# A decoder layer with experts: three job tables in place of two, and the first five jobs between the stages of the last tiles

## The diff under test

A table of 9 jobs over the first 8 tiles is put ahead (`first_table`, `first_jobs`); the second table now spans 12 tiles and gives the next 8 jobs, less what the first gave (`given`, `given_next`, `given_lane`); the last gives 22. The order of work of every engine from tile 11 on is written anew. TensorE runs jobs 0 to 4 in one PSUM bank (gate, up and down of a job in the same bank, one job after another) among the stages of tiles 14 and 15; the 14 matrix products on dummy data (`keep_warm`) of that stretch go. The copies of `y` for jobs 13 to 16 move from VectorE or the loop to ScalarE.

```diff
+FIRST = 9
+FIRST_TILES = 8
+NARROW = 5
-EARLY = 13
-EARLY_TILES = 10
-EARLY_LANES = 16
+EARLY = 17
+EARLY_TILES = 12
+EARLY_LANES = 32
...
+        def gu_bank(j):
+            return gu_ps[0 if j < NARROW else j % 3]
+        def y_bank(j):
+            return gu_ps[0][:, 0:D] if j < NARROW else y_ps[j % 2]
...
+        def listed(j):
+            if j < FIRST:
+                return first_jobs, EARLY_LANES, 0, FIRST
+            if j < EARLY:
+                return early, EARLY_LANES, FIRST, EARLY
+            return table, LANES, EARLY, JOBS
...
                 if j == 0:
+                    sp.wait_ge(first_ready, 1)
+                    sp.wait_ge(scattered[0], FIRST_SENT[0])
+                    sp.wait_ge(scattered[1], FIRST_SENT[1])
+                if j == FIRST:
                     sp.wait_ge(early_ready, 1)
...
             def gate_up(j):
                 if j == 0:
                     after(pe, x1_ready, NT - 1)
-                elif j < 3:
+                elif j < NARROW:
+                    after(pe, y_ready, j - 1)
+                elif j < NARROW + 3 and j % 3 == 0:
+                    after(pe, y_ready, NARROW - 1)
+                elif j < NARROW + 3:
                     after(pe, tanh_ready, NT - 1)
...
             project_o(14)
+            turn_first_table()
             count_early()
...
             project_o(15)
-            keep_warm(4, ko_bank)
+            turn_g(0)
+            gate_up(0)
+            turn_g(1)
             turn_xn(13)
             cross_attend(14)
             route(13)
+            down(0)
+            turn_g(2)
             turn_xq(15)
-            keep_warm(4, ko_bank)
             turn_a(14)
+            gate_up(1)
             cross_scores(15)
             cross_project(14)
+            down(1)
+            turn_g(3)
+            gate_up(2)
+            cross_attend(15)
+            down(2)
             turn_early_table()
-            keep_warm(6, ko_bank)
-            cross_attend(15)
             turn_xn(14)
+            gate_up(3)
             pe.wait_ge(early_ready, 1)
             rank(12)
             turn_a(15)
             route(14)
+            down(3)
+            turn_g(4)
             cross_project(15)
-            turn_g(0)
-            gate_up(0)
+            turn_g(5)
+            gate_up(4)
+            gate_up(5)
             turn_xn(15)
-            turn_g(1)
             route(15)
-            gate_up(1)
-            turn_g(2)
-            down(0)
-            turn_g(3)
-            gate_up(2)
+            down(4)
+            down(5)
             rank(14)
...
(GpSimd)
             fill_rows(10)
-            scatter(8, 0)
+            line(12)
             scatter(10, 0)
-            x2_power(14)
-            line(13)
-            fill_rows(12)
             scatter(10, 3)
             scatter(10, 1)
+            x2_power(14)
+            fill_rows(12)
+            send(0)
+            send(1)
+            send(2)
+            scatter(10, 2)
             x2_power(15)
-            scatter(10, 2)
             scatter(12, 1)
...
-FULL = 15
-EARLY_SENT = (192, 128)
+FULL = 19
+BY_ACT = 13
+FIRST_SENT = (128, 128)
+EARLY_SENT = (192, 192)
```

More of the change, by code:

```diff
@@ L340, in decoder_layer @@
         early = sb("early", [1, 2 * EARLY_LANES], I32)
+        first_jobs = sb("first_jobs", [1, 2 * EARLY_LANES], I32)
+        given = sb("given", [P, E + 1])
+        given_next = sb("given_next", [P, E])
+        given_lane = sb("given_lane", [P, 1])
+        spread = sb("spread", [P, E])
         taken = sb("taken", [P, E + 1])
@@ L439, in look_up @@
             def look_up(j):
-                n = min(LOOK, (EARLY if j < EARLY else JOBS) - j)
-                tab, lo = (early, j) if j < EARLY else (table, j - EARLY)
+                tab, _, start, stop = listed(j)
+                n, lo = min(LOOK, stop - j), j - start
                 _, s = nc.values_load_multi_w_load_instructions(
@@ L490, in _ @@
             load_job(15)
+            load_job(16)
+            load_job(17)
+            load_job(18)
+            load_job(19)
             for i in range(FULL, JOBS - 1):
@@ L745, in rank, with count_first @@
                 ins.then_inc(rank_done, 2)
+            def count_first():
+                after(pe, total_ready, FIRST_TILES - 1)
+                after(pe, x2_ready, FIRST_TILES + 2)
+                after(pe, logit_ready, FIRST_TILES + 1)
+                mm(early_count_ps, ones_b, total_b[:, 0], stop=False)
+                mm(early_count_ps, ones_b, total_b[:, 1], start=False)
             def keep_warm(n, dst):
@@ L772, in step @@
                     project_q(i + 1)
+                if i == FIRST_TILES + 5:
+                    count_first()
                 if pair_at(i, 5):
@@ L800, in count_early, with turn_first_table @@
             def count_early():
-                after(pe, total_ready, EARLY_TILES - 1)
+                after(pe, total_ready, EARLY_TILES - 3)
                 after(pe, x2_ready, 12)
                 after(pe, logit_ready, 11)
+                after(pe, both_ready, EARLY_TILES - 1)
+                pe.wait_ge(first_step, 1)
                 mm(early_count_ps, ones_b, total_b[:, 0], stop=False)
-                mm(early_count_ps, ones_b, total_b[:, 1], start=False)
+                mm(early_count_ps, ones_b, total_b[:, 1], start=False, stop=False)
+                mm(early_count_ps, ones_b, both_b[:, 0], start=False, stop=False)
+                mm(early_count_ps, ones_b, both_b[:, 1], start=False)
+            def turn_first_table():
+                pe.wait_ge(first_step, TABLE_STEPS)
+                after(pe, oT_ready, NT - 2)
+                for c in range(2):
+                    ins = mm(first_table_ps[:, c * EARLY_LANES:(c + 1) * EARLY_LANES],
+                             jval[:, c:c + 1], ident[:, 0:EARLY_LANES])
+                ins.then_inc(first_done, 1)
             def turn_early_table():
-                pe.wait_ge(early_step, TABLE_STEPS)
+                pe.wait_ge(early_step, TABLE_STEPS + 1)
                 after(pe, x2_ready, 14)
@@ L832, in expert @@
             def expert(j):
-                where = (early[0:1, EARLY_LANES + j:EARLY_LANES + j + 1] if j < EARLY
-                         else table[0:1, LANES + j - EARLY:LANES + j - EARLY + 1])
+                tab, lanes, start, _ = listed(j)
+                where = tab[0:1, lanes + j - start:lanes + j - start + 1]
                 return nc.values_load(
@@ L913, in _ @@
             route(14)
+            down(3)
+            turn_g(4)
             cross_project(15)
-            turn_g(0)
-            gate_up(0)
+            turn_g(5)
+            gate_up(4)
+            gate_up(5)
             turn_xn(15)
-            turn_g(1)
             route(15)
-            gate_up(1)
-            turn_g(2)
-            down(0)
-            turn_g(3)
-            gate_up(2)
+            down(4)
+            down(5)
             rank(14)
-            turn_g(4)
-            gate_up(3)
+            turn_g(6)
             count_rows()
[L929 to L933, removed]
             turn_g(7)
-            down(2)
             gate_up(6)
-            down(3)
             turn_g(8)
@@ L940, in _ @@
             gate_up(8)
-            down(4)
             turn_g(9)
-            down(5)
-            turn_table()
             down(6)
+            down(7)
             turn_g(10)
@@ L949, in _ @@
             gate_up(10)
-            down(7)
             down(8)
@@ L953, in _ @@
             gate_up(11)
+            down(9)
+            turn_g(13)
+            turn_table()
             gate_up(12)
-            turn_g(13)
-            down(9)
-            down(10)
             turn_g(14)
@@ L961, in _ @@
             gate_up(14)
+            down(10)
+            gate_up(15)
+            turn_g(16)
             down(11)
             down(12)
+            gate_up(16)
+            turn_g(17)
+            down(13)
+            down(14)
+            turn_g(18)
+            gate_up(17)
+            down(15)
+            turn_g(19)
+            gate_up(18)
+            down(16)
             for i in range(FULL, JOBS + 2):
@@ L1114, in take_y @@
                 act.wait_ge(y_out[k], 16 * (j // RING))
-                if j == FULL - 2:
+                if j == BY_ACT:
                     after(act, y_ready, j - 1)
-                copy(y_sb[k][:, :], y_ps[j % 2]).then_inc(y_ready, 1)
+                copy(y_sb[k][:, :], y_bank(j)).then_inc(y_ready, 1)
             turn_xn(11)
+            evacuate_q(15)
+            evacuate_v(14)
+            router_exp(11)
             evacuate_k(15)
-            evacuate_q(15)
-            router_exp(11)
-            evacuate_v(14)
+            gates(15)
             turn_p(14)
-            gates(15)
-            carry(11)
             turn_a(12)
@@ L1137, in _ @@
             cross_tanh(14)
+            turn_g(0)
             cross_exp(14)
+            gate(0)
+            turn_xn(13)
+            turn_g(1)
             router_exp(12)
```

(361 more changed lines are left out.)

78 lines of the change are left out of this document (25 added, 53 removed).

## What the kernel has to compute

```python
x = x + self_attention(layernorm(x))
x = x + cross_attention(layernorm(x), ctx, ctx, mask)
xf = layernorm(x, gamma, beta).reshape(2048, 128)
probs = softmax(clip(xf @ router_w.T))
topk_p, topk_i = top_k(probs, 2)                 # dense_gate: topk_p at topk_i, else 0
for e in range(8):
    gate, up = split((xf * dense_gate[:, e:e+1]) @ gate_up_w[e].T)     # 256 + 256 columns
    out = out + (silu(gate) * up) @ down_w[e].T
return x + out
```

## Baseline

| what | value |
|---|---|
| time, median of 3 runs | 252.33 us (251.87 to 253.49) |
| profiled execution: its time, its span | 251.89 us, 250.1 us |
| TensorE (PE) busy | 220.4 us, 88% of the span |
| VectorE (DVE) busy | 187.4 us, 75% |
| ScalarE (ACT) busy | 148.9 us, 60% |
| GpSimd (POOL) busy | 128.1 us, 51% |
| mean granted TensorE clock | 0.956 |
| chain that ended last, largest shares | PE 14%, DMA 7%, SyncE's queue 6%, DVE 4% |

### One profiled run, no edit

The page is one execution under the profiler, slowest core; times in us unless marked ns, Lnnn a source line. Parts: engine busy times, 40 slices in busy tenths (PEclk is TensorE's granted clock), DMA queues, the critical chain, the costliest instruction groups (busy, mean ns, idle before and its releaser), DMA issues. The chain is left out here.

```text
span 250.1 us, 9539 instructions
## 1 busy us (share of the span) xinstructions
PE 220.4 (88%) x3357; PEld 184.2 (74%) x3360; DVE 187.4 (75%) x794; ACT 148.9 (60%) x349; POOL 128.1 (51%) x200
## 2 busy tenths in 40 slices
PE   8889999999999999999999998877998899899600
PEld 2677877887877877877877865556998799899500
DVE  2657677889889889888787986888795877667323
ACT  2365767877877877877877876525433355555300
POOL 1112213414536746847745455767477777656620
PEclk9999999999999999999999999985899999999955
DMA  7896999400000000000000000067766988776556
GB/s 221 242 346 265 413 409 405 185 3 4 3 25 14 11 26 16 11 24 19 24 11 16 12 13 26 24 202 229 211 193 201 268 277 239 237 253 205 181 174 171
DMA packets 24526, 36.31 MB, mean 145 GB/s; under 512 B 3726, under 2 KB 14225, under 8 KB 24224
## 3 DMA queue, kind: packets, MB, share of 16 engines
q1 hardware_dynamic: 20272, 29.98, 36.6%
q0 software_dynamic: 2272, 4.27, 4.9%
q10 hardware_dynamic: 1936, 1.46, 1.9%
HBM read 21.26 MB, written 14.89 MB: 145 GB/s over the span
## 5 line engine op out<-in xcount | busy, mean ns | idle before, releaser
L1918 POOL TENSOR_TENSOR rstd<-var,cst 128x1 f32<-128x1 f32 (+1 forms) x32 | 20.8, 650 | 69.0 <-DVE var L1316 49.4
L2019 POOL DMA_INDIRECT results<-y_sb,meta x39 | 38.8, 994 | 16.2 <-DVE xw_sb L1689 7.8
L506 PE MATMUL six<-gT_sb,gu_sb 128*128 128x128 f32 x312 | 44.2, 289 | 0.5 <-ACT gT_sb L983 0.4
L506 PEld LDWEIGHTS six<-gT_sb,gu_sb 128*128 128x128 f32 x312 | 40.1, 202 | 1.0 <-issue 0.6
L1977 POOL DMA_INDIRECT slots<-pay,slot_i x32 | 34.2, 1070 | 9.6 <-issue 5.6
L1103 ACT ACTIVATE jsilu<-six 128x256 f32<-128x256 f32 x39 | 15.0, 384 | 19.4 <-PE six L506 18.8
L506 PE MATMUL six<-downT_sb,hidT 128*128 x156 | 24.2, 282 | 1.6 <-DVE hidT L1672 1.5
L1672 DVE TENSOR_TENSOR hidT<-jsilu,six 128x256 f32<-128x256 f32 x39 | 16.2, 417 | 11.1 <-PE six L506 9.2
L1029 ACT ACTIVATE etanh<-six,xscale 128x1024 f32<-128x1024 f32 x16 | 17.8, 1114 | 8.5 <-PE six L506 8.5
L506 PEld LDWEIGHTS six<-downT_sb,hidT 128*128 128x128 f32 x156 | 20.7, 195 | 2.5 <-issue 2.3
L506 PEld LDWEIGHTS six<-wo_sb,oT_sb 128*128 128x128 f32 x128 | 15.5, 191 | 6.5 <-issue 6.5
(11 more groups left out here) (157 smaller groups left out, 526.6 us busy)
## 6 DMA issues: line engine op xcount, KB each, us to landing
gu_sb<-in_guT SPq DMA_DIRECT2D x39, 256.0 KB
slots<-empty_sb SPq DMA_DIRECT2D x16, 528.0 KB, 5.9
g_sb<-slots SPq DMA_DIRECT2D x39, 66.0 KB
ctxT_all<-in_ctxT SPq DMA_DIRECT2D x1, 1024.0 KB, 9.6
downT_sb<-in_downT SPq DMA_DIRECT2D x1, 1024.0 KB, 8.7
y_all<-results SPq DMA_DIRECT2D x4, 256.0 KB, 3.6
x_all<-in_x SPq DMA_DIRECT2D x2, 320.0 KB, 3.7
results<-y_sb,meta POOLq DMA_INDIRECT x39
```

The source lines that it names most:

```text
L506: return pe.matmul(o, lhsT=l, rhs=r, start=start, stop=stop, **kw)
L1918: nc.gpsimd.tensor_tensor(dst, src, half[:, 0:dst.shape[1]], ALU.pow).then_inc(semaphore, 1)
L2019: nc.gpsimd.indirect_dma_start(results, bass.IndirectOffsetOnAxis(meta[j % (2 * RING)][:, 0:1].bitcast(I32), 0), y_sb[k][:, :], None, boun ...
```

## On the chip

Change in run time: +1.5%.

The changed kernel took 256.14 us (median of 4 runs, 255.87 to 257.07), the kernel before, run beside it, 252.62 us: a ratio of 1.0151, 95% interval 1.0111 to 1.0191. It is 3.5 us slower by the medians, where 5.2 us less was forecast. The profiled execution is the longest of the four: 257.07 us, span 255.3 us, against 251.89 and 250.1 before, so the two profiles lie 5.2 us apart.

A forecast was written before the change was run, and what follows sets the result against it. The prediction took TensorE as the later limit, at 1.48 us a job, so work finished before that stretch moves the end. 5.0 - 2 + 0.7 + 1.5 = 5.2 us off 252.33 gave 247.1 us, range 243.5 to 251.5.

The forecast's parts named there:

- 3.4 jobs more ahead of the marker: TensorE before rank(14): six whole jobs done instead of 2.6, each worth 1.48 us, a gain of 5.0 us.
- the marker moves: rank(14) on TensorE, at 176.12 us before, comes at about 178 us behind five serial jobs: 2 us lost.
- behind the marker: After rank(14): gains of 0.7 us from TensorE's clock and 1.5 us from shorter waits for job rows.
- the length of a serial job: First five jobs in one bank, gate_up to copy before the next starts: 3.1 us each, 15.5 us for five.
- 159: Time in us put for project_o(15) on TensorE, with the transpose of job 0 right behind it.
- the strongest way to lose: VectorE's fixed order with a third table, and half clock, stretch serial jobs to 5 us: about 255 us; slower given 0.12.
- The half clock: TensorE at half clock during the five serial jobs, helping stretch each to 5 us and rank(14) to 187 us.
- The 0.7 us for the clock: Behind rank(14), TensorE no longer starts the jobs at half clock: a gain of 0.7 us.
- The 1.5 us for the waits on the last table: Two TensorE waits of 0.72 us for the last table's first job rows mostly go, four more jobs lying ahead: 1.5 us gained.

## Afterwards

### Why the forecast failed

The main cause of the measured outcome: ScalarE's order in the changed kernel puts the Silus of the first six jobs between the Exps of cross-attention and routing, so it loads a function table 7 times instead of once between 155 and 185 us, 1.28 us each. With tanh in place of Silu for these jobs, which needs no load next to Exp and so leaves one of the seven, and with all else as in the change, the kernel took 247.86 us instead of 256.14; these six jobs then no longer give the layer's values, but have the same sizes, order and waits. By the ratios to the kernel before, timed beside each (0.9868 and 1.0151), the six loads cost 7.1 us, with some 2 us either way by the intervals. Put alone into the kernel before, six such loads cost 5.8 us by the ratio. With tanh for these jobs in the kernel before, the time stayed where it was (ratio 0.9988), so it is the loads and not the function.

The forecast measured the change at a marker, the ranking of tiles 14 and 15 on TensorE (176.12 us before), and added what was done before it and lost behind it. Its terms, in us of gain, beside the profiles (the end is that of TensorE's last product: 235.66 us before, 240.70 after, 231.58 with tanh):

| term | forecast | changed kernel | changed, one load |
|---|---|---|---|
| 3.4 jobs more ahead of the marker | +5.0 | +5.0 | +5.0 |
| the marker moves | -2 (178) | -8.5 (184.62) | -1.4 (177.53) |
| behind the marker | +2.2 | -1.5 | +0.5 |
| sum, at TensorE's last product | +5.2 | -5.0 | +4.1 |

The third row is what is left of the measured end after the first two; as the profiles lie 5.2 us apart and the medians 3.5, up to 1.7 us in the column of the changed kernel may be the spread of executions.

- The step that failed is the length of a serial job: gate_up, Silu, product, down, copy, said to take 3.1 us with Silu at 0.39. In jobs 0, 1, 2 and 5 that Silu was the second thing that ScalarE did for the job: a load of 1.28 us stood ahead of it, and another behind it wherever an Exp followed. From one `gate_up` to the next the first four jobs took 4.4, 4.3, 5.5 and 5.3 us, 4.9 on average; with one load left they took 3.8, 3.4, 3.3 and 4.0, 3.6 on average. That is 5.2 of the 7.1 us by which the marker came earlier without the loads. Job 3 has no load of its own: its 5.3 us fell into a stretch at a granted clock of 0.58, after TensorE had been busy 2.87 of 5 us, and with one load left the clock was 1.00 there. A smaller part was missing too: the 3.1 us held no work of TensorE on the tiles, which stands between the products of one job and the next. With one load left TensorE was busy 13.90 of the 15 us from 155 to 170 us, so much of the 0.5 us more than forecast is likely that work; no run separates it from the waits.
- With tanh for six jobs (3.6 us a job) the marker comes where it was forecast, 177.53 us against 178. That is luck in part, as two errors meet there: the first job began at 155.3 us, not at 159, and the jobs and what follows them took about as much longer.
- The forecast named VectorE as the strongest way to lose: jobs stretched to 5 us, marker at 187, 255 us in all. The size was right (4.9 us, 184.6, 256.1) and the cause wrong. VectorE was busy 2.17 of 5 us from 165 to 170 us in the changed kernel and itself waited 5.4 us for ScalarE's Silu. The half clock, which the forecast named beside VectorE, came in part: from 170 to 180 us the clock stood at 0.58 and 0.73, and the `gate_up` of jobs 4 and 5 took 2.92 us where two take 1.95 at full clock; with one load left they took 1.95. The direct wait for the shared bank was 0.3 us; no run gave these jobs a second bank, so what the bank costs in all is not shown.
- The 0.7 us for the clock did not come. TensorE was busy 1.80 of 5 us from 180 to 185 us, and the clock stood at 0.50 (1.2 of 2.4 GHz) from 185 to 190 us, behind the marker; the `gate_up` of two jobs took 3.62 us there. Even with one load it was at 0.63 and 0.69 from 175 to 185 us, and the first three `gate_up` behind the marker took 5.0 us, where three at full clock take 3.0. No run put the 14 dummy products back, so what share of this their removal has stays open. These rows are the changed kernel's windows (length, busy us of PE, PEld, DVE, ACT, POOL, then the clock):

```profile
165.00:170.00 5.00, 2.87 (x48) 2.46 (x48) 2.17 (x18) 3.59 (x5) 3.54 (x6) 1.00 0.24 81
170.00:175.00 5.00, 4.86 (x36) 3.94 (x35) 3.81 (x23) 1.66 (x5) 1.95 (x2) 0.58 0.14 43
175.00:180.00 5.00, 3.96 (x28) 3.30 (x24) 2.81 (x15) 1.94 (x4) 2.61 (x3) 0.73 0.45 116
180.00:185.00 5.00, 1.80 (x16) 1.41 (x16) 2.96 (x18) 2.81 (x7) 4.34 (x8) 0.95 0.45 149
185.00:190.00 5.00, 4.84 (x24) 4.49 (x24) 4.10 (x27) 1.32 (x5) 1.39 (x3) 0.50 0.18 54
```

- The 1.5 us for the waits on the last table did not come in the changed kernel either: four more jobs lie ahead of that table, but it needs the ranking of tiles 14 and 15, which came later, and a wait of 1.50 us stands at its first rows where there were two of 0.72. All waits of TensorE for rows of jobs behind 185 us come to 2.5 us before, 2.2 in the changed kernel and 0.8 with one load, so without the loads this term came.

The row that would have told it stood in the profile of before, in the chain that ended last, just ahead of the `jsilu` of 0.39 us on the same line:

```profile
170.66 1.28 ACT L1103
```

The forecast took the second and passed over the first. ScalarE's new order, which the cut of the diff does not print, then says how often it returns: `cross_exp(14)`, `gate(0)`, `router_exp(12)`, `router_exp(13)`, `gate(1)`, `cross_exp(15)`, `gate(2)`, and later `router_exp(14)`, `router_exp(15)`, `gate(5)`, where each `gate` is a Silu and each `exp` an Exp. Of such a turn the Trainium skill, "ScalarE: Activation LUTs", section "What ACT_TABLE_LOAD costs", says that it takes about 2.66 us, of which 1283 ns are the load and the rest a drain. The load agrees with the trace (1.28 us), the drain does not: from the end of the Exp at 157.08 us to the Silu at 158.40 there are 1.32 us. Six turns so take ScalarE 6 x 1.32 = 7.9 us, where an estimate by that page's figure is 16.

### What to carry to other kernels

When work is moved between the stages of other work, list for each engine what state it must change at every seam, not only its busy time and its waits; on ScalarE that is the function table, and a run of Exp, Silu, Exp, Silu pays for a load at each turn. A short load is dear when it falls into a serial chain: in the kernel before, where ScalarE was busy 5.74 of 10 us from 155 to 165 us, two thirds or more of the loads put in reached the end. The group of functions to keep together can be read from the trace, as an activation that follows another kind without a load between. The Trainium skill, "ScalarE: Activation LUTs", section "Table sets: the hidden batching unit", gives the rule that functions are loaded as named sets. The seven loads here agree with it.

### What the runs showed of the hardware

Tanh ran right behind a Silu without a load (163.19 us in the changed kernel), and the Exp behind that Tanh needed one (164.33 us); with Exp before it, Tanh needed none either (no load from 155 to 179 us in the changed kernel with tanh for six jobs). So Tanh is at hand with either table, and a Silu written by way of Tanh could stay next to the Exps; this was not tried, nor what its further operations would cost on VectorE. A Silu on one column per partition (128x1, 0.20 us), put into the kernel before, drew the same 1.28 us load as one on 256 columns.
